# A piecewise order for the first attention stage, and the last pair routed one batch at a time

**Profile.** The page is one execution under the profiler, slowest core; times in us unless marked ns, Lnnn a source line. Parts: engine busy times, 40 slices in busy tenths (PEclk is TensorE's granted clock), DMA queues, the critical chain, the costliest instruction groups (busy, mean ns, idle before and its releaser), DMA issues.

```text
span 692.6 us, 14376 instructions
## 1 busy us (share of the span) xinstructions
PE 534.6 (77%) x4784; PEld 402.2 (58%) x4784; DVE 392.9 (57%) x2324; ACT 343.6 (50%) x785; POOL 320.3 (46%) x408
## 2 busy tenths in 40 slices
PE   4888786239999404789999999999999940799980
PEld 3756654127877302367676867676777620488770
DVE  4768856204334103778898888898989411233430
ACT  5878864102222004177878787878786720222210
POOL 2225557620488850123263636262625134038787
PEclk9999996559999855599999999999999965699996
DMA  4881112021984332333344444343433010336433
GB/s 111 194 263 58 45 52 64 17 62 52 216 168 38 35 57 76 108 102 111 108 135 121 140 129 134 108 126 119 122 95 98 13 46 13 86 64 105 68 38 34
DMA packets 68165, 64.61 MB, mean 93 GB/s; under 512 B 8632, under 2 KB 57393, under 8 KB 68092
## 3 DMA queue, kind: packets, MB, share of 16 engines
q1 hardware_dynamic: 51672, 49.85, 25.1%
q0 software_dynamic: 16336, 13.55, 12.5%
q10 hardware_dynamic: 84, 0.29, 0.1%
HBM read 35.86 MB, written 30.99 MB: 97 GB/s over the span
## 4 chain that ended last, share of the span: by engine, by line
PE 39%; POOL 16%; issue 16%; DVE 13%; DMA 8%; ACT 6%; SPq 2%; POOLq 0%; DVEq 0%; ACTq 0%
PE PS L1219 34%; POOL out L884 7%; PE PS L1216 5%; POOL xbuf L862 5%; DMA qs<-qk_parts 3%; DVE junk L1190 2%; DMA qk_parts<-parts 2%; ACT xn L631 2%; DMA acc<-ye,nums 2%; DVE bn L951 1%; SPq L563 1%; DVE nmx L1041 1%; DMA xbuf<-xr,sidx 1%; POOL acc L884 1%; DMA xe<-xbuf 1%
## 5 line engine op out<-in xcount | busy, mean ns | idle before, releaser
L862 POOL DMA_INDIRECT xbuf<-xr,sidx x128 | 125.8, 983 | 123.2 <-DVE sidx L1021 90.2
L1190 DVE CUSTOM_DVE_ANT_0 junk<-PS,causal 128x128 bf16<-128x128 f32 (+1 forms) x512 | 152.6, 353 | 31.3 <-PE PS L1219 29.0
L802 ACT ACTIVATE px<-PS 128x768 f32<-128x768 f32 x128 | 102.0, 804 | 11.7 <-PE PS L1219 10.7
L1219 PE MATMUL PS<-qs,ks 75*128 75x256 bf16 (+1 forms) x512 | 96.7, 248 | 0.4 <-ACT px L802 0.3
L1219 PE MATMUL PS<-ks,qs 72*128 72x128 bf16 (+1 forms) x512 | 84.5, 255 | 9.1 <-DVE mx L1190 4.5
L1219 PE MATMUL PS<-xeT,w_sb 128*128 128x320 f32 x256 | 81.4, 468 | 4.6 <-issue 2.7
L1219 PE MATMUL PS<-later,ident_b 128*128 128x128 bf16 x512 | 84.5, 220 | 0.0
L884 POOL DMA_INDIRECT acc<-ye,nums x40 | 62.1, 1554 | 47.5 <-DVE nums L1102 28.4
L884 POOL DMA_INDIRECT out<-ye,nums x40 | 61.9, 1548 | 43.0 <-DVE nums L1102 29.3
L1219 PE MATMUL PS<-w_sb,hT 128*128 128x128 f32 x640 | 76.2, 275 | 3.9 <-DVE ye L1122 3.9
L1219 PEld LDWEIGHTS PS<-w_sb,hT 128*128 128x128 f32 x640 | 74.8, 192 | 6.5 <-DVE ye L1122 4.3
(11 more groups left out here) (141 smaller groups left out, 986.0 us busy)
## 6 DMA issues: line engine op xcount, KB each, us to landing
qs<-qk_parts SPq DMA_DIRECT2D x96, 96.0 KB
ks<-qk_parts SPq DMA_DIRECT2D x31, 288.0 KB
w_sb<-w SPq DMA_DIRECT2D x24, 256.0 KB, 3.2
qk_parts<-parts SPq DMA_DIRECT2D x32, 192.0 KB, 2.4
xe<-xbuf SPq DMA_DIRECT2D x32, 131.0 KB
xbuf<-fill POOLq DMA_DIRECT2D x2, 1310.0 KB, 15.2
xbuf<-fill SPq DMA_DIRECT2D x2, 1310.0 KB, 12.3
X<-x SPq DMA_DIRECT2D x16, 128.0 KB, 2.2
```

The source lines that it names most:

```text
L802: nc.scalar.activation(px[:, n, :, :], PS[:, EXPS + 2 * (n % 2):EXPS + 2 * (n % 2) + 2, 0:SC], ACT.Exp, scale=SCALE).then_inc(e_exp, 1)
L862: nc.gpsimd.indirect_dma_start(out=xbuf[k][s % TOPK], out_offset=bass.IndirectOffsetOnAxis(ap=sidx[:, rp, s:s + 1], axis=0), in_=xr[:, rp, ...
L1190: ins = nc.vector.tensor_tensor_reduce(out=junk[:, half, j, c0:c1], in0=PS[:, SCORES + j % 2, c0:c1], in1=causal[:, c0:c1], scale=1.0, sca ...
L1219: return nc.tensor.matmul(dst, w, x, start=start, stop=stop)
```

**Timings so far.**

| what | us |
|---|---|
| median of 3 runs (691.34 to 695.16) | 694.96 |
| the profiled execution, time / span | 694.4 / 692.6 |
| busy of 20 us, from 60 to 80 us: PE / ACT / DVE / POOL | 16.09 / 15.92 / 15.47 / 13.15 |
| last pair in A: logits matmul `PS L1219 x2` / its eviction `lgT L662` | 1.89 / 0.69 |
| last pair in A: transposes of the logits `PS L1216 x4` | 0.61 |
| granted clock, 120 to 140 us (end of A) and 560 to 590 us (end of C) | 0.50 |

**Task.**

```python
x = x + attn_a(layernorm(x), W_qkv, b_qkv)          # one head of 128, softmax(QK^T / sqrt(128)) V
x = x + ffn(layernorm(x), gate_w, gate_b, W1, b1, W2, b2)
x = x + attn_b(layernorm(x), qw, kw, vw, ow)        # 16 heads of 8, causal
x = x + ffn(layernorm(x), ...)                      # the same weights again

def ffn(x):                                         # 8 experts, top 2, CAP = 320 slots for each expert and choice
    probs = softmax(x @ gate_w.T + gate_b)
    topk_prob, topk_idx = top_k(probs, 2)
    for c in range(2):
        pos = cumsum(one_hot(topk_idx[:, c])) - 1 at the chosen expert   # the slot, in order of tokens
        xbuf = zeros.at[topk_idx * CAP + pos].set(x, mode='drop')
        yb = relu(xbuf @ W1 + b1) @ W2 + b2
        y += yb[slot] * prob * (pos < CAP)
```

**Change tried.** Attention A no longer goes through a common loop over pairs: each engine has its own list of small pieces (one batch's part of a step), each with an offset that says for which pair it is done in a unit (`s0` for this pair, `turn0@1` for the next, `r_count@-2` for the second before). The norm of the pair three ahead and the routing norm of a finished pair share one rsqrt and one Newton step on 8 columns. The softmax's sums come from a column of ones appended to V, the scale goes into q, the logits come tokens-first from `r_gate` (no transposes), `xr` has three spaces in turn, and routing of the last pair goes through the steps once for each batch (`a`, `b`), in attention A and at the end of C. The Newton step is five operations in place of seven. The other pairs of attention C still use `r_logits` and `r_shift`.

```diff
+END_OF_C = ("late late late late pv_old r_statsa r_rsqrta t_tile0 t_tile1 r_newtona r_norma t_turn r_turna t_out "
+            "t_store r_statsb r_gatea r_rsqrtb r_expa r_newtonb r_choosea r_normb r_choose2a r_onehota r_turnb "
+            "r_counta r_gateb r_slotsa r_expb r_chooseb r_choose2b r_onehotb r_countb r_slotsb")
+PE_OF_A = ("o1@-1 s0 r_gate@-2 turn0@1 s1 turn1@1 pt0 proj0@1 o0 pt1 proj1@1 r_count@-2 r_turn@-1")
+ACT_OF_A = ("r_turn@-2 qk1 n_norm1@1 e0 xT0@1 rsqrt@-1 r_gate@-2 r_count@-2 r_exp@-2 pts0 xT1@1 e1 r_norm0@-1 "
+      "r_norm1@-1 pts1 qk0@1 n_norm0@2")
+DVE_OF_A = ("newton@-2 r_choose2@-3 v0 r_onehot@-3 n_stats@2 x0@-1 r_count@-3 r_slots@-3 v1 x1@-1 m0 r_stats_a@-1 "
+      "r_turn@-2 r_gate@-2 m1 r_choose@-2")
+END_OF_A = ("r_statsa r_rsqrta r_newtona r_norma r_statsb r_rsqrtb r_newtonb r_turna r_normb r_gatea r_expa "
+            "r_turnb r_choosea r_choose2a r_onehota r_gateb r_counta r_slotsa r_expb r_chooseb r_choose2b "
+            "r_onehotb r_countb r_slotsb")
+SPACES = 3
...
+    def all_of_a(words, piece, route):
+        words = [(w.split("@") + [0])[:2] for w in words.split()]
+        for i in UNITS_OF_A:
+            for p, later in words:
+                j = i + int(later)
...
+                        route(p, j, j, j % SPACES, 0, R)
...
+                        piece(p, j)
+        for word in END_OF_A.split():
+            p, part = word[:-1], "ab".index(word[-1])
+            route(p, PAIRS - 1, PAIRS - 1 + part, (PAIRS - 1) % SPACES, part * T, (part + 1) * T)
...
+    def fast_newton(dve, st, y, m, t0, t1, t2, r, nr, signal):
+        st.done(nc.vector.tensor_tensor(t0, y, y, ALU.mult))
+        st.wait()
+        st.done(nc.vector.scalar_tensor_tensor(t1, m[:, :, 1], EPS, t0, ALU.add, ALU.mult))
+        st.wait()
+        st.done(nc.vector.tensor_scalar(t2, t1, -0.5, 1.5, ALU.mult, ALU.add))
+        st.wait()
+        st.done(nc.vector.tensor_tensor(r, t2, y, ALU.mult))
+        st.wait()
+        nc.vector.scalar_tensor_tensor(nr, m[:, :, 0], -1.0, r, ALU.mult, ALU.mult).then_inc(signal, 1)
...
 # ACT, the wait ahead of a pair's second norm
-                if spaces == 2:
-                    act.wait_ge(scat[rp], (i - rp) * (SCATTERED // 2) + FILLED)
+                    if j >= SPACES:
+                        act.wait_ge(scat[j % SPACES], j // SPACES * SCATTERED + (FILLED if j % SPACES < TOPK else 0))
...
 # GpSimd
-        pairs_of_a(attend)
-        for i in range(PAIRS - 2, PAIRS):
+        for j in range(PAIRS):
             for s in range(R * TOPK):
-                scatter(0, i, i % 2 if i < PAIRS - 1 else 2, s)
+                scatter(0, j, j % SPACES, s)
...
 # PE, logits and the product with V
+            elif p == "r_gate":
+                k, dst = bank(p)
+                for t in range(t0, t1):
+                    ins = mm(dst[:, t * E:(t + 1) * E], xrT[:, tile(t)], gate_sb[:, :])
+                ins.then_inc(m_full[k], 1)
...
-                        ins = mm(PS[:, 4 + par, tile(t)], probT[:, par, kt, tile(t)], v_sb[:, rp, par, kt, :], kt == 0, kt == T - 1)
+                        ins = mm(PS[:, 4 + par, t * (D + 1):(t + 1) * (D + 1)], probT[:, par, kt, tile(t)],
+                                 v_sb[:, j % 2, par, kt, :], kt == 0, kt == T - 1)
...
 # DVE
-                nc.vector.tensor_scalar(nb[:, par, :], nmx[:, par, :], SCALE, None, ALU.mult).then_inc(a_nb, 1)
...
+                    for ld in x_ld:
+                        dve.wait_ge(ld, j * 16 + 16)
+                    need(dve, a_rstd, j)
+                for t in range(R):
+                    ins = nc.vector.bn_stats(abn[:, w + t, :], X[:, j * R + t, :])
...
+            elif p == "newton":
+                w = norms_of_a(j)
+                dve.wait_ge(a_rsqrt, j + 4)
...
+                fast_newton(dve, st, ay0[:, w], am[:, w, :], at0[:, w], at1[:, w], at2[:, w], arstd[:, w], anmr[:, w], a_rstd)
...
 # all engines, the end of C
-        for p in ["pv_old"] + LAST:
-            piece(p, B, 0, 0, PAIRS)
+        end_of_c(piece, route)
```

More of the change, by code:

```diff
@@ L324, in batches_of_c, with end_of_c, norms_of_a @@
             batch(b, b % 2, b // 2)
[L326 to L340, removed]
+    def all_of_a(words, piece, route):
[3 more added lines that the diff above has]
+                j = i + int(later)
+                routed = p[:2] == "r_"
+                first = -3 if p in ("rsqrt", "newton") else 0
+                if first <= j < (PAIRS - 1 if routed or p in ("rsqrt", "newton") else PAIRS):
+                    if p in ROUTE:
+                        route(p, j, j, j % SPACES, 0, R)
+                    else:
+                        piece(p, j)
+        for word in END_OF_A.split():
+            p, part = word[:-1], "ab".index(word[-1])
+            route(p, PAIRS - 1, PAIRS - 1 + part, (PAIRS - 1) % SPACES, part * T, (part + 1) * T)
+    def end_of_c(piece, route):
+        for word in END_OF_C.split():
+            if word[-1] in "ab":
+                part = "ab".index(word[-1])
+                route(word[:-1], PAIRS - 1, GROUPS_OF_A + PAIRS - 1 + part, 1, part * T, (part + 1) * T)
+            else:
+                piece(word, B, 0, 0, PAIRS)
     def shared_of_attention_a(shared):
-        for _ in range(PAIRS * SHARED_OF_A // 2):
+        for _ in range(SHARED_OF_A):
             shared.next("")
[L347 to L355, removed]
+    def norms_of_a(j):
+        return slice(0 if 0 <= j < PAIRS - 1 else R, 2 * R if j + 3 < PAIRS else R)
     def before_units(ahead, piece):
@@ L518, in experts @@
                 load_w1(e)
-            for rp, pairs in enumerate((PAIRS // 2 + k * PAIRS, PAIRS // 2 - 1, 1)):
+            for rp, pairs in enumerate((3 + k * NORMED, 3 + k, 2)):
                 sp.wait_ge(scat[rp], SCATTERED * pairs + (FILLED if rp < 2 else 0))
@@ L608, in _ @@
         batches_of_c(batch)
-        for p in ["pv_old"] + LAST:
-            piece(p, B, 0, 0, PAIRS)
+        end_of_c(piece, lambda p, *_: p in ("r_turn", "r_gate", "r_count") and shared.next(p))
         experts(1)
@@ L640, in full, with route @@
             return k
-        def route(p, i, g, rp, spaces):
+        def route(p, i, g, rp, t0, t1):
             if p == "r_rsqrt":
-                rsqrt(1, g, slice(0, R))
-            elif p == "r_norm":
-                if spaces == 2:
-                    act.wait_ge(scat[rp], (i - rp) * (SCATTERED // 2) + FILLED)
[L649 to L652, removed]
-                else:
-                    normalise(1, g, xr[:, rp], 0, i * R, R)
-            elif p == "r_norm2" and spaces == 1:
-                normalise(1, g, xr[:, rp], R // 2, i * R + R // 2, R // 2)
+                rsqrt(1, g - NORMED, slice(t0, t1))
+            elif p in ("r_norm", "r_norm2"):
+                if g >= GROUPS_OF_A and rp == 0:
+                    act.wait_ge(scat[rp], (i + 3) * SCATTERED + FILLED)
+                elif g < GROUPS_OF_A and i >= SPACES:
+                    act.wait_ge(scat[rp], i // SPACES * SCATTERED + (FILLED if rp < TOPK else 0))
+                if t1 - t0 == R:
+                    first = p == "r_norm"
+                    t0, t1 = (0, R // 2) if first else (R // 2, R)
+                    normalise(1, g - NORMED, xr[:, rp], t0, i * R + t0, R // 2, not first)
+                else:
+                    normalise(1, g - NORMED, xr[:, rp], t0, i * R + t0, t1 - t0)
             elif p == "r_turn":
                 k = full(p)
-                nc.scalar.activation(xrT[:, :], PS[:, MISC + k, :], ACT.Copy).then_inc(m_free[k], 1)
+                nc.scalar.activation(xrT[:, t0 * P:t1 * P], PS[:, MISC + k, t0 * P:t1 * P], ACT.Copy).then_inc(m_free[k], 1)
             elif p == "r_logits":
@@ L685, in attend @@
-        def attend(i, rp):
-            def exps(par):
-                act.wait_ge(a_nb, i * 2 + (par + 1))
+                nc.scalar.activation(ex[:, t0:t1, :], sh[:, t0:t1, :], ACT.Exp).then_inc(r_ex, 1)
+        def attend(p, j):
+            par = int(p[-1]) if p[-1] in "01" else 0
+            at = j * 2 + par
+            if p == "rsqrt":
+                w = norms_of_a(j)
+                need(act, r_var, j + 1)
+                need(act, n_var, min(j + 4, PAIRS))
+                need(act, a_rstd, j + 3)
+                st.done(nc.scalar.activation(alnv[:, w], am[:, w, 1], ACT.Ln, bias=eps_t[:, 0:1]))
+                st.wait()
+                nc.scalar.activation(ay0[:, w], alnv[:, w], ACT.Exp, scale=-0.5).then_inc(a_rsqrt, 1)
+            elif p in ("n_norm0", "n_norm1", "r_norm0", "r_norm1"):
+                if p[0] == "n":
+                    act.wait_ge(a_rstd, j + 1)
+                    need(act, a_t, at - 1)
+                    w, dst = R + par * T, xn[:, par * T:(par + 1) * T]
+                else:
+                    act.wait_ge(a_rstd, j + 4)
+                    if j >= SPACES:
+                        act.wait_ge(scat[j % SPACES], j // SPACES * SCATTERED + (FILLED if j % SPACES < TOPK else 0))
```

(199 more changed lines are left out.)

179 lines of the change are left out of this document (62 added, 117 removed).

**Predicted.** The prediction took the kernel, where the change acts first, as bound by the order of its engines, then by GpSimd. It took 7 us off attention A and 7 off C's end: 695 - 7 - 7 = 681 us, range 673 to 690.

**After the run.** The edit saved 4.6% of the run time.

The kernel now takes 662.68 us (median of 4 runs, 661.82 to 667.17) against 694.9 us; the ratio is 0.954, 95% interval 0.9497 to 0.9583. That is 32 us less where 14 were forecast, and outside the range of 673 to 690 us. The profiled execution took 662.01 us, its span is 660.2 us.

A forecast was written before the change was run, and what follows sets the result against it.

The forecast's parts named there:

- Faster, through the scatters and the end of C: Whole kernel: 7 us less in attention A, whose end hangs on GpSimd's scatters, and 7 at C's end; chance 0.83.
- The time per pair and the start of the scatters: Attention A: about 9 us of work, 11 us of time per pair; first scatter moves from 45.4 to about 52 us.
- the slip: Attention A: some of the gain from 143.0 to 134 us is lost, so 7 us is taken for the stage.
- the unit of delay: Attention A: a pair's slots are found a unit later, moving the first scatter from 45.4 to about 52 us.
- The third space: Attention A: three buffers instead of two, since the seventh pair's normalising waited for the fifth pair's scatters, ending at 109.5 us.
- The last pair of A as a limit: End of attention A: statistics start at about 110 us; some 16 us of steps and four scatters (5.1 us) give 131.
- The end of C: Last residual to last scatter, 25.3 us: four scatters leave (5.1), half tiles and logits save about 4, halves return 2; 7 less.
- The removed work: Attention A: logits matmul and its eviction go (1.89 and 0.69 us), norm steps and softmax sums get shorter.
- The strongest way to the other side: Attention A: fixed order blocks an engine, 14 us per pair, stage ends 12 us later, 700 us; chance of slower 0.04.

**Why the prediction was wrong in size.**

**The main cause.** Of 32.4 us of span, 21.2 come from attention A, whose last scatter starts at 121.8 us instead of 143.0. GpSimd scatters eight pairs at 10.2 us each; before, it stood 18.8 us waiting for slots between pairs, after, 1.0 us, and its first scatter starts 4.1 us earlier. Two bounds near 13 to 14 us a pair lay close together in the kernel before, and both had to go. One is the coarse order of the pieces: with three spaces and less work kept and a coarse order like the old one put back, the kernel took 690.23 us and the stage's last scatter started at 143.5 us. The other is the time for which a space of normalised rows is held, 26.9 us, or 13.4 per pair with two spaces: with two in place of three the changed kernel took 682.34 us and the last scatter started at 137.3 us. The third space by itself in the kernel before gave 695.57 us, a ratio of 0.9988, and its last scatter started 3.4 us earlier.

**Faster, through the scatters and the end of C: right in direction.** The forecast of GpSimd as the bound after the change is what the trace shows, eight pairs in a row almost without gaps. GpSimd is held for 0.97 us by one scatter of 128 rows and starts the next 0.3 us later. The Trainium skill, "DMA: Bandwidth & Descriptors", section "SWDGE vs HWDGE vs iDMA", has GpSimd's own cores compute the descriptors of its DMAs; this agrees with an engine occupied per scatter. The Trainium skill, "DMA: Bandwidth & Descriptors", section "Anatomy of one DMA", puts descriptor generation as "small, variable" within a fixed cost of about 2 us. Here the last scatter lands 2.14 us after its start, once at the stage's end, and GpSimd's 1.28 us from one start to the next, 64 times, set the time; how much of the 0.97 us is descriptor generation no run here shows.

**The time per pair and the start of the scatters: this step failed.** The prediction took 9 us of work and 11 us of time per pair, put the first scatter at 52 us because the slots are found a unit later, added eight pairs of 10.2 us for an end at 134 us, and let 2 of the 9 us slip. Measured: slots at 40.2, 50.0, 59.7 and 68.5 us, 9.4 us apart, and the first scatter at 41.3. That alone is 10.7 of the 14 us missed; 2 are the slip, and 1.3 come from setting an end (134) against a start (143.0). The 9 us of work were sized well; the two idle microseconds per pair added on top were not there, as TensorE is busy 19.94 of 20 us from 60 to 80 us. The old idle time was put down to engines waiting in general and carried over in part, instead of asking which loops made it. The sum also left its own figure aside: at 11 us a pair the slots come slower than GpSimd's 10.2, so scatters without gaps did not follow from it, and that they came is due to the 9.4 us. Why the unit of delay cost nothing is argued and not tried: at 9.4 us instead of 13.1 a later unit still comes earlier in time.

**The third space: right thing seen, wrong worth.** The prediction read its use from one wait at the stage's end, that of the seventh pair's norm. Its true worth shows only at the new pace: 15.5 us of stage A with the fine order, 3.4 us in the kernel before. The loop can be added up from the trace of the kernel before: norm to slots, eight scatters, landing is 27.5 us for the fifth pair there, or 13.8 per pair with two spaces, close to the 13.1 us that a pair took.

**The last pair of A as a limit: it was none.** The prediction saw it ending at 131 us against 134 for GpSimd. Its slots are computed at 101.1 and 103.9 us, GpSimd starts its scatters at 112.9, and with this pair routed whole the kernel took 663.33 us, no difference.

**The end of C: right in size, by terms that were not.** The prediction took 7 us: four of eight scatters leave the path (5.1), half tiles and the missing logits matmul save 4, the interleaved halves give back 2. Measured 8.2 (25.3 to 17.1 us). No scatter left the path: all eight still start behind the last residual, 8.9 us from the first to the last where it was 9.0. Nearly the whole saving is in the wait for the first slots: from the last residual to the first scatter it was 16.3 us before and is 8.1 after. With the last pair of C routed whole that wait was 14.1 us and the sum 23.1, so the division brings 6.0 and the logits and Newton step 2.2. That the total came near is luck.

**The removed work: not enough by itself, and tried only in part.** The prediction counted 1.89 us for the logits matmul, read at a granted clock of 0.50; at 1.00, which the stage has up to 80 us, it takes 1.02 us. With this product put back on TensorE ahead of seven pairs the stage ended 0.7 us later and a pair took 10.2 us, with TensorE busy 20.00 of 20 us. It is slack only as long as a pair takes the engines no longer than GpSimd's 10.2 us. The work taken off ScalarE and VectorE was not put back. An estimate from the kernel before, its busiest engine 16.1 of 20 us at 13.1 us a pair, gives 10.5 us a pair with all of the old work, which would cost about 2 us over seven pairs. With that work gone and the coarse order kept, the stage ended at 143.5 us, so it does not bring the 21 us. The kernel's total with the product put back rose to 668.89 us mostly through a later stretch with the same program, so that total says little of the work.

**The strongest way to the other side** (a blocked piece stops an engine, 14 us a pair) did not come with three spaces, but with two it did: the norm that waits for a landed scatter stops ScalarE and TensorE behind it, at 13.4 us a pair. Even so that stage ended 5.7 us earlier than in the kernel before.

**What to carry to other kernels.**

When an engine is idle while all others are too, list every loop that returns to the same buffer, divide its length by the number of buffers, and compare it with the order's own pace and the slowest engine's work; where two loops lie close together, removing one shows little (5.7 us and 3.4 us here, 21.2 for both), and their change has to be tried together. An in-order engine whose work can start as soon as it is fed, here 64 scatters at 1.28 us, turns the first feed plus its own sum into the stage's end, and everything beside it into slack, the finer cutting of the last pair too. Where an order halves a step at a stage's end, see in the trace which wait got shorter: here not the scatters, but the wait for the first slots. Compare variants by anchors in the trace as well as by totals: stretches with the same program differed here by up to 8 us.

**What the runs showed of the hardware.**

The same program from A's last scatter to C's last residual took 414.5 to 422.4 us in the profiles with the changed kernel's code there. In the pair compared, the granted clock over the second 20 us of attention C's start was 0.57 in one and 0.80 in the other, means of stretches at 0.50 (1.2 GHz) and 1.00 (2.4 GHz); the first 20 us had 0.50 and 0.59, with TensorE busy under half of them in both. It came back to 1.00 and held there for over 100 us from 157.3 us after A's last scatter in one and from 148.1 us in the other. What decides when it rises stayed open.

At a granted clock of 1.00 the logits product of 512 columns (two matmul rows) took 1.02 us, and 1.89 us at 0.50.
